# Experts' outputs scaled by their gates on ScalarE into SBUF, then added to the users' rows by VectorE once a slot

## The chip, the cores and the metric

The kernel runs on one core of one Trainium2 chip, as one launch. The metric is the device time of that launch in microseconds. Engines are called as in the profile: PE is TensorE (PEld its weight loads), ACT is ScalarE, DVE is VectorE, POOL is GpSimd and SP is SyncE.

## The reference

Two layers follow each other on 10,000 rows of 128 columns: a graph layer over a dense adjacency matrix, and a feed-forward layer with four experts, of which two are chosen for each row by a graph attention over some 500,000 edges.

```python
x = x + relu(adj @ (item_feat @ W_item.T + b_item) + layernorm(x) @ W_user.T + b_user)
y = layernorm(x)
scores = mean_over_heads(layernorm(gat(y @ W_gat, edge_index)))      # 4 scores a row
topk_s, topk_i = top_k(scores, 2);  w = softmax(topk_s)
for e in range(4):
    g = where(topk_i == e, w, 0).sum(-1)                             # the gate of expert e
    out = out + g[:, None] * (gelu(y @ W1[e] + b1[e]) @ W2[e] + b2[e])
x = x + out
```

## The kernel before

A **first pass** multiplies the adjacency matrix, writes the new rows `x` to DRAM (`x1_dram`), and sorts the edges. A **second pass**, the one that the change touches, does the attention and the experts.

The second pass cuts the rows into 20 batches (`NB`) of 512 rows, which are 4 blocks (`UB`) of 128; the last batch has 272 rows in 3 blocks. Each engine runs its own hand-ordered list, `body(i)` for i from 0 to 22, and the lists meet only at semaphores. In one body, a slot of the pipeline, lie

- the edges of batch i: PE's `spread_as` (L1352, called `rows(tri, heads)` in the body) writes one of four PSUM banks, and DVE's `maxima` (L1683, called `highest(tri)`) reduces it. There are 8 groups `tri` of 4 heads, 32 such pairs in a body, and a bank is written again only when its maximum is taken. `top` closes the batch, and PE's `spread_am` of the next body needs it;
- the softmax of the edges of batch i-1: DVE `logits`, ACT `weights` (Exp), DVE `payload`, then ACT `cut` and DVE `residue` by turns (three cuts, two residues), then PE `gather_sum` and DVE `sums`. The GpSimd queue gathers the rows for them, up to four batches ahead;
- the experts' first layer of batch i-1: PE `layer1` (L1383, `first(f)`, f from 0 to 7), ACT `gelu` (L1538, `activate(f)`). There is one PSUM bank `hid`, so the matmul f waits for the Gelu f-1;
- the experts' second layer of batch i-3 (`LAG`): PE `layer2` (L1394), called as `second(b, front)` and `second(b, back)` for block b. There is one bank `experts` of 4 x 128 columns, so block b waits until block b-1 has been read. Only the last two batches have four more banks. DVE's `combine(i, b)` (L1749) reads the bank and adds it to the rows `x1u`, one expert after the other.

Every second body, from body 3 on, has the gates of two batches: `gate_ranks` and `gate_shares` on DVE in odd bodies, `gate_variance` at the end of even ones, with ACT's `deviation` and `gates` between.

ACT copies the turned one-hots (`copied`), writes their masks (`masked`), and copies `asT` (`copy_turned`). Its list and those of PE and DVE are strictly in order: what stands behind a wait waits too. PE's order in the second half of a body is

```python
second(0, front); rows(4, (0,)); second(0, back); rows(4, (1, 2)); first(4); rows(4, (3,))
rows(5, (0, 1, 2)); second(1, front); rows(5, (3,)); second(1, back); rows(6, (0,)); first(5)
gather_sum(i - 1); rows(6, (1, 2)); second(2, front); rows(6, (3,)); turn_as(i + 1); rows(7, (0,))
first(6); rows(7, (1, 2)); second(2, back); rows(7, (3,)); first(7); second(3, front); second(3, back)
```

SP's queue does, for each batch, `lanes(i)` (the one-hots' input of DVE's `hots(i)`), `store(i - 4)` and `ffn_rows(i)`, in this order; a store waits for the semaphore of `combine`.

Of the kernel before, what the change touches and what calls it, by code (L numbers as in the profile page):

```python
# [5 lines left out]
ALU = mybir.AluOpType  # L6
# [6 lines left out]
P = 128  # L13
# [63 lines left out]
def adj_ffn_kernel(nc, x, adj, item_feat, W_item, b_item, W_user, b_user, W_gat, att_src, att_dst, b_gat,  # L77
                   ln_gamma, ln_beta, W1, b1, W2, b2, edge_index, out):
    N, D = x.shape
# [66 lines left out]
    with ExitStack() as ctx:  # L146
# [983 lines left out]
        with two:  # L1130
# [40 lines left out]
            b2_parts = tsb("b2_parts", [PARTS, EXP * D], BF16)  # L1171
            yTu = tsb("yTu", [P, 2, BATCH])
            x1u = tsb("x1u", [P, NX, UB, D])
            hidden = tsb("hidden", [P, NHB, NF, BATCH])
            bg = tsb("bg", [P, HE])
            gamma = tsb("gamma", [P, HE])
# [67 lines left out]
            s_hid = sem("hidden_multiplied")  # L1244
            s_gelu = sem("hidden_activated")
            s_ex = sem("experts_multiplied")
            s_comb = sem("experts_combined")
            s_outst = [sem(f"out_stored{k}") for k in range(NX)]
            s_dve = sem("vector_step")

# [15 lines left out]
            @block.sync  # L1266
            def _(sp):
                sp.dma_start(nodes[:, :, :], table.rearrange("(b p) c -> p b c", p=P)).then_inc(s_in, 16)
                sp.dma_start(last_row[:, :], table[N - 1, :].partition_broadcast(P)).then_inc(s_in, 16)

                def lanes(i):
                    if i >= 2:
                        sp.wait_ge(s_hotT, i - 1)
                    sp.dma_start(lane_bc[:, i % 2, :], lanes_dram[i * UB:(i + 1) * UB, :].rearrange("b c -> (b c)")
                                 .partition_broadcast(P)).then_inc(s_bc[i % 2], 16)

                def ffn_rows(i):
                    if i >= 2:
                        sp.wait_ge(s_hid, (i - 1) * NF)
                    sp.dma_start(yTu[:, i % 2, :], yT_dram[i]).then_inc(s_y2[i % 2], 16)  # L1280
                    if i >= NX:
                        sp.wait_ge(s_outst[i % NX], i // NX * 16)
                    sp.dma_start(x1u[:, i % NX, :, :], x1_dram[i * BATCH:(i + 1) * BATCH, :].rearrange(
                        "(t p) f -> p t f", p=P)).then_inc(s_x2[i % NX], 16)

                def store(i):
                    sp.wait_ge(s_comb, i * UB + blocks_of(i))
                    at, n = i * BATCH, LAST_ROWS if i == NB - 1 else BATCH
                    whole, over = divmod(n, P)
                    sp.dma_start(out[at:at + whole * P, :].rearrange("(t p) f -> p t f", p=P),  # L1290
                                 x1u[:, i % NX, 0:whole, :]).then_inc(s_outst[i % NX], 16)
                    if over:
                        sp.dma_start(out[at + whole * P:at + n, :], x1u[0:over, i % NX, whole, :]
                                     ).then_inc(s_outst[i % NX], 16)

                lanes(0)
                sp.dma_start(w1_sb[:, :, :], W1.rearrange("e f c -> f e c")).then_inc(s_w1, 16)
                with nc.allow_non_contiguous_dma(reason="1024 biases, once"):
                    sp.dma_start(b1_sb[:, :, :], b1.rearrange("e (k f) -> f e k", f=P)).then_inc(s_w1, 16)
                sp.dma_start(b2_row[:, :], b2.rearrange("e f -> (e f)").unsqueeze(0)).then_inc(s_b2r, 16)  # L1300
                for t, a in ((bg, b_gat), (gamma, ln_gamma), (beta, ln_beta)):
                    sp.dma_start(t[:, :], a.partition_broadcast(P)).then_inc(s_norm, 16)
                ffn_rows(0)
                sp.dma_start(w2_sb[:, :, :, :], W2.rearrange("e (k f) c -> f e k c", f=P)).then_inc(s_w2, 16)
                for i in range(1, NB):
                    lanes(i)
                    if i >= NX:
                        store(i - NX)
                    ffn_rows(i)
                for i in range(NB - NX, NB):  # L1310
                    store(i)
                for k in range(NX):
                    over = 16 if k == (NB - 1) % NX and LAST_ROWS % P else 0
                    sp.wait_ge(s_outst[k], (NB - k + NX - 1) // NX * 16 + over)
# [14 lines left out]
            def _(pe):  # L1329
# [64 lines left out]
                def layer2(i, b, experts):  # L1394

                    n = i * UB + b
                    if experts[0] == 0:
                        if b == 0:
                            pe.wait_ge(s_gelu, (i + 1) * NF)
                        if n >= 1:  # L1400
                            pe.wait_ge(s_comb, bank_before(n))
                        if n == SPARE_FROM:
                            pe.wait_ge(s_mx, NB * MX)
                        nc.tensor.matmul(bank_of(n)[:, :, :], onesb[:, :], b2_parts[:, :], start=True, stop=False,  # L1404
                                         skip_group_check=True)
                    for e in experts:
                        for k in range(HALVES):
                            mm = nc.tensor.matmul(bank_of(n)[:, e, :], hidden[:, i % NHB, e * HALVES + k, b * P:(b + 1) * P],  # L1408
                                                  w2_sb[:, e, k, :], start=False, stop=(k == HALVES - 1),
                                                  skip_group_check=True)  # L1410
                    if experts[-1] == EXP - 1:
                        mm.then_inc(s_ex, 1)
# [79 lines left out]
            def _(act):  # L1492
# [45 lines left out]
                def gelu(i, f):  # L1538
                    act.wait_ge(s_hid, i * NF + f + 1)
                    if f == 0 and i >= NHB:  # L1540
# [2 lines left out]
                    nc.scalar.activation(hidden[:, i % NHB, f, 0:cols_of(i)], hid_ps[:, 0:cols_of(i)], ACT.Gelu,  # L1543
                                         bias=b1_sb[:, e, k:k + 1]).then_inc(s_gelu, 1)

                def body(i):
                    now, ahead, behind = i < NB, i + 1 < NB, 1 <= i <= NB
                    group, coming = group_of(i), group_of(i + 1)

                    def activate(f):  # L1550
                        if behind:
# [26 lines left out]
                    parted(1)  # L1578
                    parted(2)
                    activate(4)  # L1580
                    masked(0)
                    activate(5)
                    masked(1)
                    if ahead:
                        copy_turned(i + 1)
                    activate(6)
                    activate(7)
                    masked(2)
                    if coming is not None:
                        deviation(coming)  # L1590

# [12 lines left out]
            def _(dve):  # L1604
# [136 lines left out]
                def gate_shares(g):  # L1741
                    dve.wait_ge(s_ged, g + 1)
                    link(v.scalar_tensor_tensor(out=gexp[:, :, :], in0=order[:, :, :], scalar=1.5, in1=gexp[:, :, :],
                                                op0=ALU.is_lt, op1=ALU.mult))
                    link(v.tensor_reduce(col[:, 1, :], gexp[:, :, :], AX_X, ALU.add))
                    link(v.reciprocal(col[:, 2, :], col[:, 1, :]))
                    link(v.tensor_tensor(gate[:, :, :], gexp[:, :, :], wide(col[:, 2, :], EXP), ALU.mult))

                def combine(i, b):  # L1749

                    if b == 0:
                        dve.wait_ge(s_x2[i % NX], (i // NX + 1) * 16)
                    dve.wait_ge(s_ex, i * UB + b + 1)
                    for e in range(EXP):
                        ins = v.scalar_tensor_tensor(out=x1u[:, i % NX, b, :], in0=bank_of(i * UB + b)[:, e, :],  # L1755
                                                     scalar=gate[:, i % PAIR * UB + b, e:e + 1], in1=x1u[:, i % NX, b, :],
                                                     op0=ALU.mult, op1=ALU.add)
                        if e < EXP - 1:
                            link(ins)
                        else:  # L1760
                            ins.then_inc(s_comb, 1)
# [30 lines left out]

                def body(i):
                    j = i - LAG
                    blocks = blocks_of(j) if j >= 0 else 0
                    now, ahead, behind = i < NB, i + 1 < NB, 1 <= i <= NB
                    group, coming = group_of(i), group_of(i + 1)

                    def highest(tri):
                        if now:  # L1800
                            maxima(i, tri)

                    def gated(b):
                        if b < blocks:
                            combine(j, b)

                    highest(0)
                    if group is not None:
# [2 lines left out]
                        logits(i - 1)  # L1811
                    highest(1)
                    highest(2)
                    if behind:
                        payload(i - 1)
                    highest(3)
# [4 lines left out]
                    highest(4)  # L1821
                    if behind:
                        residue(i - 1, 2)
                    gated(0)
                    if ahead:
                        hots(i + 1)
                    highest(5)
                    if ahead:
                        sources(i + 1)
                    gated(1)  # L1830
                    highest(6)
                    if behind:
                        sums(i - 1)
                    highest(7)
                    gated(2)
                    if now:
                        top(i)
                    if coming is not None:
                        gate_variance(coming)
                    gated(3)  # L1840

                hots(0)
                constants()
# [338 lines left out]
```

## Time and profile before

| | |
|---|---|
| median of 3 runs | 2656.41 us (2655.9 to 2659.03) |
| the profiled execution: its time, its span | 2656.15 us, 2654.3 us |
| busy in the span: PE, DVE, ACT, POOL | 86%, 76%, 40%, 39% |
| second pass: PE, DVE, ACT from about 1868 us on | 7 to 8, 8, 4 tenths |
| busy time of DVE on `combine` (L1755, 296 + 20 instructions) | 103.4 + 7.0 us |

The profile is one execution. Busy shares are means over two passes with different limits, so the second pass is read by itself: times are given from the start of the span, and an idle time stands in brackets with the instruction that ended it.

### The profile page before, as it was taken

The page shows a single profiled execution, that of the slowest core. Times are in us where ns is not written, and L with a number is a line of the kernel's source. Part 1 is how long each engine was busy: PE and PEld are TensorE (multiplying, and loading weights), DVE is VectorE, ACT ScalarE, POOL GpSimd, SP SyncE. Part 2 cuts the span into 40 slices and gives each one's busy share as a digit, 9 for nine tenths or more (in the row PEclk, how much of TensorE's full clock was granted, in tenths as well). Part 3 has the DMA queues.
Part 4 walks back from the last instruction along what each step waited for, and adds up shares of the span by engine and source line. Part 5 has one row for each costly group of instructions (what it writes and reads, how often), then busy time and mean ns, then how long its engine had stood idle before and what let it go on. Part 6 is the DMA issues. An engine that isn't in the chain of part 4 may idle for free. (4 is left out here: it accounts for less than half of the span.)

```text
span 2654.3 us, 35640 instructions
## 1 busy us (share of the span) xinstructions
PE 2283.2 (86%) x10080; PEld 1276.1 (48%) x10080; DVE 2025.2 (76%) x3564; ACT 1062.1 (40%) x2939; POOL 1039.0 (39%) x1007
## 2 busy tenths in 40 slices
PE   4498999899899999999999999993477887877877
PEld 4133333334343446555556556573235554555545
DVE  8699999999898975555555555542578888888885
ACT  3101111111111126666657566583244444444442
POOL 6300000000000047776776761003777777666400
PEclk9699999999999999999999999996679988888898
DMA  6699999999999999999999999955122222221210
GB/s 132 167 263 267 263 260 261 252 273 275 252 285 259 280 281 237 221 245 222 218 236 234 219 223 253 211 138 114 10 50 58 42 50 58 57 54 36 55 37 15
DMA packets 872051, 468.79 MB, mean 177 GB/s; under 512 B 83233, under 2 KB 863601, under 8 KB 871362
## 3 DMA queue, kind: packets, MB, share of 16 engines
q1 hardware_dynamic: 444386, 246.59, 39.3%
q10 hardware_dynamic: 396192, 211.20, 34.5%
q0 software_dynamic: 31296, 8.92, 3.5%
q8 instruction: 77, 1.26, 0.2%
q14 instruction: 100, 0.82, 0.1%
HBM read 449.33 MB, written 17.20 MB: 176 GB/s over the span
## 5 line engine op out<-in xcount | busy, mean ns | idle before, releaser
L806 PE MATMUL acc<-turned,h_items 128*128 128x512 f32 (+1 forms) x3120 | 1393.7, 595 | 64.8 <-DVE turned L1058 63.4
L1058 DVE STREAM_TRANSPOSE turned<-raw 128x2048 f32<-128x2048 f32 (+3 forms) x360 | 876.1, 2434 | 302.1 <-PE acc L806 232.8
L806 PEld LDWEIGHTS acc<-turned,h_items 128*128 128x128 f32 x3120 | 576.3, 193 | 743.5 <-issue 571.5
L719 POOL DMA_INDIRECT edge_lists<-pay,slot x480 | 471.3, 982 | 919.7 <-DVEq L373 751.3
L1323 POOL DMA_INDIRECT gath<-node_table,source x480 | 494.2, 1030 | 180.5 <-issue 144.2
L924 ACT ACTIVATE side_lane<-iota_lane,lane_edge 128x128 bf16<-128x128 bf16 x1472 | 443.0, 387 | 149.3 <-DVE turned L1058 80.8
L1688 DVE CUSTOM_DVE_ANT_0 junk<-as_rows,maskT 128x384 bf16<-128x384 f32 x640 | 323.3, 553 | 71.7 <-PE as_rows L1359 66.8
L767 PEld LDWEIGHTS hist_ps<-side_lane,hot_blk 128*80 128x80 bf16 x1472 | 240.4, 238 | 73.2 <-issue 69.1
L767 PE MATMUL hist_ps<-side_lane,hot_blk 128*80 128x128 bf16 x1472 | 228.0, 301 | 6.5 <-ACT side_lane L924 6.5
L1359 PE MATMUL as_rows<-asT,part_sel 96*128 96x384 bf16 x640 | 192.3, 367 | 46.5 <-DVE mx L1688 43.9
L1391 PE MATMUL hid<-yTu,w_sb 128*128 128x512 f32 (+1 forms) x320 | 196.4, 699 | 19.3 <-ACT hidden L1543 17.3
L1543 ACT ACTIVATE hidden<-hid,b_sb 128x512 f32<-128x512 f32 (+1 forms) x160 | 108.1, 676 | 184.0 <-PE hid L1391 183.4
L1408 PE MATMUL experts<-w_sb,hidden 128*128 128x128 f32 x1184 | 171.8, 294 | 0.0
L1408 PEld LDWEIGHTS experts<-w_sb,hidden 128*128 128x128 f32 x1184 | 156.1, 204 | 19.4 <-issue 17.4
L1025 DVE TENSOR_TENSOR hot_blk<-blk_bf,iota_tail 128x640 bf16<-128x640 bf16 x184 | 84.7, 461 | 97.8 <-PE hist_ps L767 97.8
L1359 PEld LDWEIGHTS as_rows<-asT,part_sel 96*128 96x128 bf16 x640 | 65.0, 107 | 147.6 <-issue 130.1
L1755 DVE SCALAR_TENSOR_TENSOR x1u<-experts,gate,x1u 128x128 f32<-128x128 f32 x296 | 103.4, 349 | 18.0 <-PE experts L1408 9.6
L867 ACT ACTIVATE ignored<-xt 128x128 bf16<-128x128 f32 x80 | 23.6, 296 | 172.0 <-issue 96.6
L1404 PE MATMUL experts<-b_parts,onesb 3*128 3x512 bf16 x74 | 29.1, 393 | 70.8 <-DVE x1u L1755 69.1
L886 ACT ACTIVATE u<-xt,shift,rdev 128x128 f32<-128x128 f32 x80 | 33.0, 483 | 137.5 <-DVE shift L1008 137.5
L728 POOL DMA_DIRECT2D edge_lanes<-bufB x1 | 0.5, 532 | 217.3 <-DVE bufB L1079 217.3
L1391 PEld LDWEIGHTS hid<-yTu,w_sb 128*128 128x128 f32 x320 | 63.3, 222 | 38.2 <-ACT hidden L1543 33.1
(269 smaller groups left out, 1858.9 us busy)
## 6 DMA issues: line engine op xcount, KB each, us to landing
raw<-in_adj_dram SPq DMA_DIRECT2D x456, 256.0 KB
raw<-in_adj_dram ACTq DMA_DIRECT2D x456, 256.0 KB
raw<-in_adj_dram ACTq DMA_DIRECT2D x228, 320.0 KB
raw<-in_adj_dram SPq DMA_DIRECT2D x228, 320.0 KB
lane_bc<-edge_lanes SPq DMA_DIRECT2D x20, 768.0 KB, 4.8
edge_lists<-pay,slot POOLq DMA_INDIRECT x480
gath<-node_table,source POOLq DMA_INDIRECT x480, 2.5
x_rows<-x ACTq DMA_DIRECT2D x20, 256.0 KB, 4.6
```

Source lines behind the costliest of these rows:

```text
L719: nc.gpsimd.indirect_dma_start(lists, bass.IndirectOffsetOnAxis(ap=slot[:, j:j + 1], axis=0), pay[:, j:j + 1], None, bounds_check=NBLK * C ...
L767: mm = nc.tensor.matmul(hist_ps[:, :], hot_blk[:, idx % 2, :, j], side_lane[:, (g0 + idx) % NSIDE, j, :], start=False, stop=False, skip_gr ...
L806: mm = nc.tensor.matmul(acc[par][:, 0:cols], h_items[:, COFF[c] + b, :], t[:, 0:cols // 32, b, :], start=False, stop=False, skip_group_che ...
L924: ins = nc.scalar.activation(side_lane[:, g % NSIDE, j, :], iota_lane[:, :], ACT.Sign, bias=lane_edge[:, g * HG + j:g * HG + j + 1])
L1058: v.transpose(turned[:, c % NT, 0:n].rearrange("p (g w) -> p g w", g=groups), span[:, 0:groups, piece * nb * 32:(piece + 1) * nb * 32]).th ...
L1323: nc.gpsimd.indirect_dma_start(gath[:, i % NG, t, :], None, table, bass.IndirectOffsetOnAxis(ap=source[:, n:n + 1], axis=0), bounds_check= ...
L1359: nc.tensor.matmul(as_ps[h][:, 0:TRI * P], part_sel[:, tri, h, :], asT[:, i % 2, :], start=True, stop=True).then_inc(s_as, 1)
L1391: nc.tensor.matmul(hid_ps[:, 0:cols_of(i)], w1_sb[:, e, k * P:(k + 1) * P], yTu[:, i % 2, 0:cols_of(i)], start=True, stop=True).then_inc(s ...
L1408: mm = nc.tensor.matmul(bank_of(n)[:, e, :], hidden[:, i % NHB, e * HALVES + k, b * P:(b + 1) * P], w2_sb[:, e, k, :], start=False, stop=( ...
L1543: nc.scalar.activation(hidden[:, i % NHB, f, 0:cols_of(i)], hid_ps[:, 0:cols_of(i)], ACT.Gelu, bias=b1_sb[:, e, k:k + 1]).then_inc(s_gelu, 1)
L1688: v.tensor_tensor_reduce(out=junk[:, h, :], in0=as_ps[n % NAS][:, 0:TRI * P], in1=maskT[:, i % 2, tri * TRI:(tri + 1) * TRI, :].rearrange( ...
L1755: ins = v.scalar_tensor_tensor(out=x1u[:, i % NX, b, :], in0=bank_of(i * UB + b)[:, e, :], scalar=gate[:, i % PAIR * UB + b, e:e + 1], in1 ...
```

## The change

ACT gets a function `scale(i, b)`. It multiplies the four experts of a block by their gates, four activations from the PSUM bank into a new SBUF buffer `scaled` of one batch, and it is this that frees the bank for PE. ACT calls it for the four blocks at four places of its list. DVE's `combine` is no longer called for each block but once a body, for the batch of the body before, between `highest(2)` and `payload`: four additions of up to 512 columns. In the last body a second call adds the last batch. The store waits for the new semaphore, `gate_shares` signals ACT, and `masked(2)` moves ahead of `activate(7)`.

```diff
+            scaled = tsb("scaled", [P, EXP, UB, D])
...
                 def store(i):
-                    sp.wait_ge(s_comb, i * UB + blocks_of(i))
+                    sp.wait_ge(s_comb, i + 1)
...
                         if n >= 1:
-                            pe.wait_ge(s_comb, bank_before(n))
+                            pe.wait_ge(s_scaled, bank_before(n))
...
+                def scale(i, b):
+                    if b == 0:
+                        act.wait_ge(s_gate, i // PAIR + 1)
+                        if i >= 1:
+                            act.wait_ge(s_comb, i)
+                    act.wait_ge(s_ex, i * UB + b + 1)
+                    for e in range(EXP):
+                        ins = nc.scalar.activation(scaled[:, e, b, :], bank_of(i * UB + b)[:, e, :], ACT.Copy,
+                                                   scale=gate[:, i % PAIR * UB + b, e:e + 1])
+                    ins.then_inc(s_scaled, 1)
...
                     activate(4)
+                    gated(0)
                     masked(0)
                     activate(5)
+                    gated(1)
                     masked(1)
                     if ahead:
                         copy_turned(i + 1)
                     activate(6)
+                    gated(2)
+                    masked(2)
                     activate(7)
-                    masked(2)
+                    gated(3)
...
-                def combine(i, b):
-                    if b == 0:
-                        dve.wait_ge(s_x2[i % NX], (i // NX + 1) * 16)
-                    dve.wait_ge(s_ex, i * UB + b + 1)
+                def combine(i):
+                    n = blocks_of(i)
+                    dve.wait_ge(s_x2[i % NX], (i // NX + 1) * 16)
+                    dve.wait_ge(s_scaled, i * UB + n)
+                    mine = x1u[:, i % NX, 0:n, :]
                     for e in range(EXP):
-                        ins = v.scalar_tensor_tensor(out=x1u[:, i % NX, b, :], in0=bank_of(i * UB + b)[:, e, :],
-                                                     scalar=gate[:, i % PAIR * UB + b, e:e + 1], in1=x1u[:, i % NX, b, :],
-                                                     op0=ALU.mult, op1=ALU.add)
+                        ins = v.tensor_tensor(mine, mine, scaled[:, e, 0:n, :], ALU.add)
...
                     highest(1)
                     highest(2)
+                    if j >= 1:
+                        combine(j - 1)
                     if behind:
                         payload(i - 1)
...
                     if behind:
                         residue(i - 1, 2)
-                    gated(0)
                     if ahead:
                         hots(i + 1)
                     highest(5)
                     if ahead:
                         sources(i + 1)
-                    gated(1)
                     highest(6)
                     if behind:
                         sums(i - 1)
                     highest(7)
-                    gated(2)
                     if now:
                         top(i)
                     if coming is not None:
                         gate_variance(coming)
-                    gated(3)
+                    if i == LAST:
+                        combine(j)
```

## Rows read from the trace of the kernel before

**Rows 1.** Windows, bodies 9 and 10: length, PE, PEld, DVE, ACT, POOL busy, clock, DMA.

```profile
2193.88:2231.96 38.08, 29.06 (x207) 18.98 (x208) 32.61 (x128) 16.58 (x23) 29.43 (x29) 0.87 0.24 52
2231.96:2268.92 36.96, 29.69 (x278) 19.35 (x274) 31.64 (x122) 18.80 (x24) 28.42 (x29) 0.95 0.24 53
```

**Rows 2.** Waits of the second pass: who waited for whom, total, times, longest.

```profile
PE experts L1404 <- DVE x1u L1755: 69.1, 45, 2.2
```

**Rows 3.** The page's costliest groups: busy us, mean ns of one, idle before.

```profile
L924 ACT ACTIVATE side_lane<-iota_lane,lane_edge 128x128 bf16<-128x128 bf16 x1472 | 443.0, 387 | 149.3 <-DVE turned L1058 80.8
...
L1755 DVE SCALAR_TENSOR_TENSOR x1u<-experts,gate,x1u 128x128 f32<-128x128 f32 x296 | 103.4, 349 | 18.0 <-PE experts L1408 9.6
...
L886 ACT ACTIVATE u<-xt,shift,rdev 128x128 f32<-128x128 f32 x80 | 33.0, 483 | 137.5 <-DVE shift L1008 137.5
```

**Rows 4.** Groups by line, second pass.

```profile
L1369 PE MATMUL am_rows_and_sums<-am_cut,hotT 128*128 128x8 bf16 x1440 | 39.3, 166 | 2.9 <-DVE am_cut L1619 2.9
...
L1670 DVE TENSOR_TENSOR pay_res<-pay_e,pay_cut 128x480 f32<-128x480 f32 x20 | 13.1, 654 | 2.7 <-ACT pay_cut L1513 2.7
```

**Rows 5.** Timeline of DVE, body 9: start, length, instruction, count, idle time before.

```profile
2205.39 0.56 DVE L1688 CUSTOM_DVE_ANT_0 junk<-as_rows,maskT 128x384 bf16<-128x384 f32 x1 [2.52 <-PE as_rows L1359]
...
2205.87 0.20 DVE L1651 COPY pay_e<-weight 128x96 f32<-128x96 f32 x1
...
2213.41 0.65 DVE L1670 TENSOR_TENSOR pay_res<-pay_res,pay_cut 128x480 f32<-128x480 f32 x1
2213.98 1.50 DVE L1755 SCALAR_TENSOR_TENSOR x1u<-experts,gate,x1u 128x128 f32<-128x128 f32 x4
2215.39 1.01 DVE L1634 TENSOR_SCALAR hotT<-lane_bc,lane_col 128x3072 bf16<-128x3072 bf16 x1
...
2218.43 0.56 DVE L1688 CUSTOM_DVE_ANT_0 junk<-as_rows,maskT 128x384 bf16<-128x384 f32 x1 [0.60 <-PE as_rows L1359]
...
2223.39 0.56 DVE L1688 CUSTOM_DVE_ANT_0 junk<-as_rows,maskT 128x384 bf16<-128x384 f32 x1 [0.31 <-PE as_rows L1359]
```

**Rows 6.** Timeline of DVE, body 10.

```profile
2241.71 0.20 DVE L1651 COPY pay_e<-weight 128x96 f32<-128x96 f32 x1
...
2252.74 0.55 DVE L1688 CUSTOM_DVE_ANT_0 junk<-as_rows,maskT 128x384 bf16<-128x384 f32 x1
```

**Rows 7.** Timeline of ACT, body 9: the third cut and the Gelu behind it.

```profile
2214.09 0.60 ACT L1513 ACTIVATE pay_cut<-pay_res 128x480 bf16<-128x480 f32 x1 [3.21 <-DVE pay_res L1670]
2214.60 0.67 ACT L1543 ACTIVATE hidden<-hid,b_sb 128x512 f32<-128x512 f32 x1
```

**Rows 8.** Timeline of PE, bodies 9 and 10.

```profile
2215.53 0.53 PE L1404 MATMUL experts<-b_parts,onesb 3*128 3x512 bf16 x1 [2.16 <-DVE x1u L1755]
...
2219.50 0.33 PE L1359 MATMUL as_rows<-asT,part_sel 96*128 96x384 bf16 x1
...
2232.73 1.10 PE L1391 MATMUL hid<-yTu,w_sb 128*128 128x512 f32 x2
...
2250.52 0.39 PE L1404 MATMUL experts<-b_parts,onesb 3*128 3x512 bf16 x1 [2.16 <-DVE x1u L1755]
...
2251.83 0.33 PE L1359 MATMUL as_rows<-asT,part_sel 96*128 96x384 bf16 x1
...
2252.89 0.33 PE L1359 MATMUL as_rows<-asT,part_sel 96*128 96x384 bf16 x1
```

**Rows 9.** Windows behind two stalls of PE; the clock is the third figure from the end.

```profile
2215.64:2219.05 3.41, 3.41 (x15) 2.99 (x15) 2.81 (x10) 1.06 (x1) 2.80 (x3) 0.50 0.14 11
...
2250.60:2253.90 3.30, 3.30 (x21) 2.50 (x22) 3.23 (x12) 1.06 (x1) 2.69 (x3) 1.00 0.12 11
```

**Rows 10.** Timeline of SP's queue at the start of body 9.

```profile
2193.99 0.40 SPq L1290 DMA_DIRECT2D out_dram<-x1u  x1
...
2196.61 0.51 SPq L1274 DMA_DIRECT2D lane_bc<-edge_lanes  x1
```

**Rows 11.** The page's DMA issues: size, median us to landing.

```profile
lane_bc<-edge_lanes SPq DMA_DIRECT2D x20, 768.0 KB, 4.8
```

More of the change, by code:

```diff
@@ L1246, in adj_ffn_kernel @@
             s_ex = sem("experts_multiplied")
-            s_comb = sem("experts_combined")
+            s_gate = sem("gates_ready")
+            s_scaled = sem("experts_scaled")
+            s_comb = sem("experts_added")
             s_outst = [sem(f"out_stored{k}") for k in range(NX)]
@@ L1544, in gelu, with gated @@
                                          bias=b1_sb[:, e, k:k + 1]).then_inc(s_gelu, 1)
+                def scale(i, b):
[8 more added lines that the diff above has]
+                    ins.then_inc(s_scaled, 1)
                 def body(i):
+                    j = i - LAG
+                    blocks = blocks_of(j) if j >= 0 else 0
                     now, ahead, behind = i < NB, i + 1 < NB, 1 <= i <= NB
                     group, coming = group_of(i), group_of(i + 1)
+                    def gated(b):
+                        if b < blocks:
+                            scale(j, b)
                     def activate(f):
@@ L1746, in gate_shares @@
                     link(v.reciprocal(col[:, 2, :], col[:, 1, :]))
-                    link(v.tensor_tensor(gate[:, :, :], gexp[:, :, :], wide(col[:, 2, :], EXP), ALU.mult))
-                def combine(i, b):
-                    if b == 0:
-                        dve.wait_ge(s_x2[i % NX], (i // NX + 1) * 16)
-                    dve.wait_ge(s_ex, i * UB + b + 1)
+                    v.tensor_tensor(gate[:, :, :], gexp[:, :, :], wide(col[:, 2, :], EXP), ALU.mult
+                                    ).then_inc(s_gate, 1)
+                def combine(i):
[3 more added lines that the diff above has]
+                    mine = x1u[:, i % NX, 0:n, :]
                     for e in range(EXP):
-                        ins = v.scalar_tensor_tensor(out=x1u[:, i % NX, b, :], in0=bank_of(i * UB + b)[:, e, :],
-                                                     scalar=gate[:, i % PAIR * UB + b, e:e + 1], in1=x1u[:, i % NX, b, :],
-                                                     op0=ALU.mult, op1=ALU.add)
+                        ins = v.tensor_tensor(mine, mine, scaled[:, e, 0:n, :], ALU.add)
                         if e < EXP - 1:
@@ L1794, in body @@
                     j = i - LAG
-                    blocks = blocks_of(j) if j >= 0 else 0
                     now, ahead, behind = i < NB, i + 1 < NB, 1 <= i <= NB
@@ L1801, in highest @@
                             maxima(i, tri)
-                    def gated(b):
-                        if b < blocks:
-                            combine(j, b)
                     highest(0)
```

## The prediction

> **What bounds the kernel now.** I read the windows of two neighbouring bodies of the second pass first. Body 9 takes 38.1 us and body 10 takes 37.0; DVE is busy for 32.6 and 31.6 of them, PE for 29.1 and 29.7, ACT for 16.6 and 18.8 [rows 1]. So DVE is the fullest engine and ACT is half empty. The table of waits then shows what DVE's late reading costs PE: 69.1 us in 45 waits for the bank `experts` [rows 2]. The change is aimed at both.
>
> The timelines show what the shares hide: the engines take turns. Early in each body DVE stands still for the last pair of `highest(2)` (2.52 us in body 9 [rows 5]); PE could not write it, for its own list was held by `first(2)`, which waits for a Gelu that stands behind the Exp, a copy and a table load on ACT. From there DVE runs in a line: `payload`, two `highest`, two `residue`. On ACT, the third cut starts as soon as the second residue is there, and the Gelu of `first(4)` stands behind that cut [rows 7]. In the kernel before nothing that PE needs for the second layer hangs on this Gelu.
>
> **What the change takes from DVE, and what it adds.** A `combine` of one block is 1.41 us from its start to that of the next instruction (2213.98 to 2215.39 [rows 5]), so a body of four loses 5.7. An addition of 512 columns is priced by the residue's subtraction, 654 ns at 480 columns [rows 4]: 0.69, and 0.72 with the link, less at the end of the chain, so 2.8 for four. DVE's own work falls by 2.9 a body.
>
> A scaling is bounded by two rows of ACT of the same size: 387 ns with one operand of a value per row, 483 with two [rows 3]. It has one, so I take 387. The following instruction on ACT starts 0.09 before the end of the one ahead (2214.09 + 0.60 against 2214.60 [rows 7]), so a block is 4 x 0.387 - 3 x 0.09 = 1.28; by the other row it is 1.65. ACT gets 5.1 us a body and stays under 24 of 37: its load does not matter, its order does. By the Trainium skill (ScalarE: Activation LUTs, Rules for kernel authors) a multiplication belongs on VectorE, not on ScalarE; per instruction the two rows here differ little, 349 ns on DVE against 387 [rows 3].
>
> **Where the additions stand.** The one `combine` stands right behind the stall of `highest(2)`, ahead of `payload`. It does not fill the stall, it follows it, so its 2.8 us are added to the line payload, highest, residue, cut, Gelu.
>
> **Where the scalings stand.** `scale(0)` stands behind `activate(4)`, which stands behind the third cut; and PE may not start `second(1, front)` before `scale(0)`. So block 1 of the second layer now waits for the end of that line. From the start of `payload` to the last pair of `highest(5)`, which PE writes right behind `second(1, front)`:
>
> - before: 12.56 in body 9 (2205.87 to 2218.43 [rows 5]) and 11.03 in body 10 (2241.71 to 2252.74 [rows 6]);
> - after, body 9: additions 2.8; `payload` to the second residue 7.54 (2205.87 to 2213.41), of which I take off 0.5 for small waits for PE, which now gets ahead: 7.0; residue to cut 0.68; cut to Gelu 0.51; Gelu 0.58 until the scaling starts [rows 7]; `scale(0)` 1.28; hand-over 0.05; `second(1, front)` 1.31 (2250.52 to 2251.83 [rows 8]); the row matmul and hand-over 0.37. Sum 14.6, so 2.0 later;
> - after, body 10: the same without the 0.9 of `gate_shares`, 13.7, so 2.6 later.
>
> The same again a step on. `scale(1)` stands behind `activate(5)`, whose matmul stands behind `second(1, back)`. From one last pair to the next, before: 4.96 (2218.43 to 2223.39 [rows 5]). After: -0.2 (the pair's own latency), 0.9 for `second(1, back)`, 0.17, 1.1 for `first(5)`, 0.04, 0.58, 1.28, 0.05, 1.31 and 0.37, which is 5.6: 0.6 later. Here two `combine` are already gone from DVE's list, and it waits anyway.
>
> From there to the body's end DVE loses the other two, 2.8. But PE cannot start `second(3)` before `scale(2)`, and the next body's first pair stands behind it. I work out 6.8 us on PE from the end of `second(2, front)` to that pair (2.8, the scaling and its hand-overs 1.45, 2.2 for `second(3)` by the 2.37 of [rows 8], 0.33) against 6.0 of DVE, so an odd body waits some 0.7. An even body has `gate_variance` to cover that, but it pays for the one before: `first(0)`, which starts 0.77 into body 10 (2232.73 [rows 8], 2231.96 [rows 1]), stands behind `spread_am`, 39.3/20 = 1.97 us [rows 4], and now starts about 2.1 in. Through Exp and Gelu that is 1.3 later at the stall of `highest(2)`. In odd bodies `gate_ranks` hides it.
>
> Sum: odd bodies 2.0 + 0.6 - 2.8 + 0.7 = +0.5, even bodies 2.6 + 0.6 - 2.8 + 1.3 = +1.7; mean +1.1.
>
> **PE's clock.** PE now stands still for 3.3 us ahead of `second(1, front)`, by the walk, instead of 2.16. Behind that 2.16 the granted clock was at half, 1.2 of 2.4 GHz, in body 9 and full in body 10 [rows 9]; the same stretch of PE took 3.97 (2215.53 to 2219.50) and 2.37 (2250.52 to 2252.89 [rows 8]). The longer stall makes the slower case the likely one in each body: +1.6. If it is granted in full, nothing is added; if the later stalls cost another such stretch, 3.2.
>
> **SP's queue and POOL.** `store(i - 4)` is now released in the middle of body i instead of ahead of it, and the next `lanes` stands behind it: 2.62 later [rows 10], landing 4.8 after that [rows 11], so 7.4 behind the additions, where DVE reaches `hots` some 6.6 to 7.5 behind them. Up to 0.9 of waiting, under the cover of the wait for `second(1, front)`; without that cover it costs 0.9 in even bodies. The gathers lie up to four batches ahead, and later bodies ask for them later: nothing.
>
> **The ends.** Body 3 scales but does not add, near zero. At the end one buffer `scaled` makes the last batch's scaling wait for the additions of the batch before, and the last block pays a scaling and four short additions (1.28 + 2.3) instead of 1.41. I take +4, between 2 and 7.
>
> **Sum.** Bodies 4 to 19 are 16: 16 x (1.1 + 1.6) = 43, and 4 at the end. The profiled execution took 2656.15 (a span of 2654.3 and 1.9 around it), the median of the runs is 2656.41, so nothing is to be corrected: 2656 + 47 = **2703 us**.
>
> **The rivals.**
>
> - **DVE bounds the body, and the waits are absorbed.** It is the fullest engine, and it loses 2.9 a body and the waits of PE lose their cause. For it: 32 busy of 37 to 38 us [rows 1]. Against it: DVE's list waits for PE's pairs at the places above, and the walk shows these coming later. It would give 2656 - 16 x 2.9 - 4 + 4 = 2610. It decides if the line to `scale(0)` is some 2 us shorter than I add up (3.5 with the clock at half): DVE alone would come to the last pair of `highest(5)` that much earlier. By the Trainium skill (Perfetto Trace Analysis, Optimizing Scalar/DVE Operations) offloading to ScalarE may make sense where VectorE is saturated, and fewer, larger operations help; that is this rival, and the trace agrees with it on the busy shares alone.
> - **Gain and wait cancel.** The waits come, but PE's clock stays full and the small waits for PE that I left in fall away: 16 x 0 to 1.1, at 2656 to 2677.
> - **More than one new stall.** Scalings of 1.65 add 0.37 at each of two to three places, about 0.9 a body, and a second stretch at half clock 1.6: 2703 + 16 x 2.5 = 2743.
>
> **How the numbers follow.** This kernel's runs tell a change from none at about 0.2%, 5 us. Chances: the forecast, 2677 to 2730, 0.58; cancelled, 2651 to 2677, 0.15, of which half is within 0.2%; DVE-bound 0.14; more stalls 0.13. From these: faster 0.14, same 0.08, slower 0.78. The range leaves out the DVE-bound case and the end of the worst one: 2650 to 2738.
>
> **What would show it.** After, the wait of PE's bias matmul of the second layer for ACT, above all ahead of block 1, at 3 us; DVE's waits for `as_rows` well over the 2 to 4 us of a body now; the cut of the second residue some 3 us later from the body's start; `x1u` additions at 0.69 and scalings at 0.39 with no table load of their own; bodies of 39 to 41 us; half clock behind block 1 in most bodies. I am wrong if the bodies are under 37: then the line to `scale(0)` is covered, or shorter than I add up.

## The result, and the profile after

The changed kernel takes 2714.3 us (median of 4, 2712.0 to 2716.4) against 2657.0 before: a ratio of 1.0215 with a 95% interval of 1.0197 to 1.0232. It is slower by 57 us; 2703 had been forecast.

The page of the changed kernel, span and first part (busy us, share of the span, instructions):

```profile
span 2714.6 us, 35730 instructions
...
PE 2312.9 (85%) x10080; PEld 1294.8 (48%) x10080; DVE 1979.7 (73%) x3328; ACT 1145.1 (42%) x3255; POOL 1041.8 (38%) x1007
```

Windows of the changed kernel: bodies 9 and 10, which answer to [rows 1], and then bodies 5 to 18 together.

```profile
2214.68:2254.87 40.19, 29.93 (x178) 18.71 (x175) 29.97 (x116) 21.46 (x39) 23.74 (x23) 0.83 0.19 47
2254.87:2294.67 39.80, 31.75 (x314) 21.60 (x313) 29.81 (x110) 22.50 (x42) 25.83 (x26) 0.91 0.20 49
...
2052.51:2618.07 565.56, 436.32 (x3341) 283.04 (x3341) 417.47 (x1562) 305.70 (x547) 328.27 (x318) 0.87 0.20 47
```

The same 14 bodies before:

```profile
2046.48:2565.93 519.45, 414.15 (x3346) 268.91 (x3346) 447.93 (x1731) 247.03 (x323) 327.51 (x319) 0.89 0.22 51
```

VectorE was relieved, though by less than forecast: 447.93 us of work became 417.47, 2.2 a body for 2.9. Yet the 14 bodies are 46 us longer, 40.4 each instead of 37.1. The work went down and the waiting went up.

Waits of the changed kernel's second pass (who waited for whom, total, times, longest), to be held against [rows 2]:

```profile
DVE junk L1713 <- PE as_rows L1362: 153.2, 132, 3.3
...
PE experts L1407 <- ACT scaled L1557: 69.6, 54, 3.0
...
DVE hotT L1659 <- DMA lane_bc<-edge_lanes: 12.1, 10, 2.6
```

PE's wait for the bank is what it was, 69.6 us for 69.1; only the engine that it waits for is another. DVE's wait for PE's pairs has more than doubled; before it was

```profile
DVE junk L1688 <- PE as_rows L1359: 66.8, 70, 2.6
```

The timelines of body 9 show why. On ACT, `scale(0)` comes behind the third cut and the Gelu of `first(4)`:

```profile
2237.03 0.60 ACT L1516 ACTIVATE pay_cut<-pay_res 128x480 bf16<-128x480 f32 x1 [2.70 <-DVE pay_res L1695]
2237.54 0.67 ACT L1546 ACTIVATE hidden<-hid,b_sb 128x512 f32<-128x512 f32 x1
2238.11 1.14 ACT L1557 ACTIVATE scaled<-experts,gate 128x128 f32<-128x128 f32 x4
```

And PE stands still for it:

```profile
2231.84 0.32 PE L1362 MATMUL as_rows<-asT,part_sel 96*128 96x384 bf16 x1 [1.86 <-DVE mx L1713]
...
2239.30 0.60 PE L1407 MATMUL experts<-b_parts,onesb 3*128 3x512 bf16 x1 [2.98 <-ACT scaled L1557]
2239.83 2.08 PE L1411 MATMUL experts<-w_sb,hidden 128*128 128x128 f32 x8
2241.70 0.53 PE L1362 MATMUL as_rows<-asT,part_sel 96*128 96x384 bf16 x1
2242.02 1.92 PE L1411 MATMUL experts<-w_sb,hidden 128*128 128x128 f32 x8
```

The pair at 2241.70 is the one that DVE waits for, 2.55 us in this body (`2242.26` in DVE's timeline). The matmuls on both sides of it take 2.08 and 1.92 us instead of about 1.1, at half clock: a window over them, the clock being the third figure from the end:

```profile
2239.30:2243.72 4.42, 4.42 (x18) 3.87 (x19) 1.76 (x8) 0.89 (x1) 3.34 (x4) 0.50 0.09 8
```

The body can be cut at DVE's marks. The means below are over bodies 5 to 18 of each profiled execution, from the starts in DVE's timeline, in us. The third row holds `payload`, two groups of maxima, the two residues and `hots`; `highest(5)` and the others are four maxima each, one for every pair that PE writes.

| stretch of the body | before | changed | difference |
|---|---|---|---|
| start to the last pair of `highest(2)` | 10.31 | 10.62 | +0.31 |
| from there to `payload` (the additions) | 0.48 | 3.27 | +2.79 |
| `payload` to the first pair of `highest(5)` | 9.79 | 9.06 | -0.73 |
| first to last pair of `highest(5)` | 1.57 | 3.50 | +1.93 |
| to the last pair of `highest(6)` | 5.17 | 6.63 | +1.46 |
| to the last pair of `highest(7)` | 2.63 | 2.64 | 0 |
| to the next body | 7.16 | 4.68 | -2.48 |
| body | 37.10 | 40.40 | +3.29 |

The gain from the removed `combine` work shows in the third row and in the last but one; the additions and the two waits for PE take more than that back.

### The profile page after: what moved, and what is told of

The parts are those of the page before. It is cut to its first block and busy times, and to the rows that moved or that the text cites. A ratio compares the mean times of both kernels' runs of the same rounds, so it can differ in the third digit from the quotient of the medians.

```text
span 2714.6 us, 35730 instructions
## 1 busy us (share of the span) xinstructions
PE 2312.9 (85%) x10080; PEld 1294.8 (48%) x10080; DVE 1979.7 (73%) x3328; ACT 1145.1 (42%) x3255; POOL 1041.8 (38%) x1007
## 5 line engine op out<-in xcount | busy, mean ns | idle before, releaser
L1411 PE MATMUL experts<-w_sb,hidden 128*128 128x128 f32 x1184 | 191.9, 318 | 0.0
L1411 PEld LDWEIGHTS experts<-w_sb,hidden 128*128 128x128 f32 x1184 | 175.3, 225 | 21.4 <-issue 19.1
L1557 ACT ACTIVATE scaled<-experts,gate 128x128 f32<-128x128 f32 x296 | 84.3, 371 | 32.6 <-PE experts L1411 28.3
L1407 PE MATMUL experts<-b_parts,onesb 3*128 3x512 bf16 x74 | 30.8, 417 | 70.9 <-ACT scaled L1557 69.6
```

## The experiments

All are the changed kernel with one thing altered, save where it is said. "Before" was run beside each of them (2659.1 in the first four, 2656.8 in the last four). The changed kernel was not run again: its 2714.3 stands beside a "before" of 2657.0, so differences to it are uncertain by some 2 us. The theory is that of the prediction: a line of work, each piece waiting for the one ahead, runs through `payload`, the cuts, a Gelu and `scale(0)` to PE, and what stands on it counts in full. The rivals are the amount of work, the clock alone, and the late load of the lanes. The shift of `masked(2)`, a small part of the change, was not tried by itself; all runs here except "The additions alone" keep it, the fastest too.

**The additions ahead of the stall.**

```diff
+                    if j >= 1:
+                        combine(j - 1)
                     highest(2)
-                    if j >= 1:
-                        combine(j - 1)
```

> The changed kernel with the one call of the additions moved ahead of highest(2), into the time in which VectorE stands still for the last pair of highest(2). Theory of the line (the additions' 2.8 us stand on the line from the stall to the Gelu that the first scaling stands behind): nearly all of 2.8 us a body is covered by the stall of 2.5 us in odd bodies and by two of 0.9 and 1.5 in even ones, so 2.3 to 2.8 less a body over 16 bodies, 37 to 45 us less: 2670 to 2677. Rival, the place does not matter since the following waits for TensorE only grow by what is saved: 2705 to 2714. Rival, the late release of the lanes' load costs the time: the store comes 2.8 us earlier here too, but only 12 us of waiting are there to be saved in all.

2670.1 us, ratio to before 1.0036 (1.0022 to 1.0050), 44 less than the changed kernel: the theory of the line. DVE's timeline of body 9 in this run, around the additions, has no wait left at `highest(2)`:

```profile
2205.26 2.86 DVE L1782 TENSOR_TENSOR x1u<-x1u,scaled 128x512 f32<-128x512 f32 x4
2208.04 0.55 DVE L1713 CUSTOM_DVE_ANT_0 junk<-as_rows,maskT 128x384 bf16<-128x384 f32 x1
...
2209.95 0.21 DVE L1676 COPY pay_e<-weight 128x96 f32<-128x96 f32 x1
```

Its mean body is 37.49. The stretch from `highest(2)` to `payload` is back at 0.48, and the start of the body grew by 0.17 only (10.62 to 10.79). So the same 2.8 us of the same work on the same engine cost all of their length at one place and next to nothing ahead of one call of `highest`, four maxima earlier.

**The scaling ahead of the cut.** On ScalarE:

```diff
                     parted(1)
+                    gated(0)
                     parted(2)
                     activate(4)
-                    gated(0)
```

> The changed kernel with the scaling of block 0 moved on ScalarE ahead of the third cut, so that it no longer stands behind that cut and the Gelu of first(4). Theory of the line: second(1, front) can start when TensorE comes to it, the wait of 2.6 to 3.0 us and the half clock behind it go away; the last pair of highest(5) comes 0.8 to 3 us earlier and that of highest(6) another 1: 2 to 4 us less a body, 2650 to 2682. Rival, the loss is the additions' place and the clock alone: under 10 us less, 2704 to 2714.

2639.5 us, ratio 0.9932 (0.9916 to 0.9949): 75 less than the changed kernel, more than was expected, and faster than before. ACT's timeline of body 9 in this run:

```profile
2207.51 0.60 ACT L1516 ACTIVATE pay_cut<-pay_res 128x480 bf16<-128x480 f32 x1 [2.25 <-DVE pay_res L1695]
2208.30 1.14 ACT L1557 ACTIVATE scaled<-experts,gate 128x128 f32<-128x128 f32 x4 [0.19 <-DVE gate L1772]
2210.80 0.60 ACT L1516 ACTIVATE pay_cut<-pay_res 128x480 bf16<-128x480 f32 x1 [1.35 <-DVE pay_res L1695]
2211.31 0.67 ACT L1546 ACTIVATE hidden<-hid,b_sb 128x512 f32<-128x512 f32 x1
```

and PE's:

```profile
2210.04 0.39 PE L1407 MATMUL experts<-b_parts,onesb 3*128 3x512 bf16 x1
2210.36 1.16 PE L1411 MATMUL experts<-w_sb,hidden 128*128 128x128 f32 x8
```

The scaling fills a time in which ACT had stood still for the residue, and block 1 starts with no wait. `highest(5)` is at 1.43, its own length, the next stretch at 4.09 instead of 6.63, and the body at 35.93. The clock over bodies 5 to 18 is 0.93 instead of 0.87. The expectation had 1 us for the second place, and it gave 2.5 (6.63 to 4.09). The fourth experiment, which changes the clock behind the stall and little else, gets 0.97 there; the rest of the 2.5 is not taken apart.

**The lanes ahead of the store.** On SyncE's queue:

```diff
+                lanes(1)
                 for i in range(1, NB):
-                    lanes(i)
+                    if i + 1 < NB:
+                        lanes(i + 1)
```

> The changed kernel with only the order of SyncE's queue changed: the load of the lanes of the next batch is issued ahead of the store, not behind it. VectorE waited 12.1 us in 10 waits for that load. If that wait is covered by the wait for the last pair of highest(5), as forecast: 0 to 5 us less, 2709 to 2714. If it is on the path: 10 to 13 less, 2701 to 2704.

2709.8 us, ratio 1.0192 (1.0175 to 1.0209): 4.6 less than the changed kernel, in the range of the covered case though at its upper end. No wait for the load is left, and the mean body is 39.99, 0.4 shorter; most of that is in even bodies (40.33 to 39.69). The stretch ahead of `highest(5)` shrinks by 0.94 (9.06 to 8.12), and the wait inside it grows by 0.69 (3.50 to 4.19): DVE comes earlier to a pair that PE has not written yet.

**The clock kept.** On TensorE, between `rows(5, (0, 1, 2))` and `second(1, front)`:

```diff
+                    if now and blocks > 1:
+                        pe.wait_ge(s_htc, (i + 1) * NTP)
+                        for t in range(UT):
+                            nc.tensor.transpose(turn_ps[:, t % TP8 * P:(t % TP8 + 1) * P], hotT[:, i % 2, t, :], identb[:, :])
                     second(1, front)
```

> The changed kernel with 24 transposes added on TensorE in the stall ahead of second(1, front), into a bank that is free then; their result is not used. They take 1.85 us at full clock of a stall of 2.6 to 3.0. If the half clock behind that stall costs what the prediction took, 1.6 us a body, it goes away: 2688 to 2700. If the clock costs little: 2710 to 2720. If the stall is shorter than the transposes, the time grows.

2682.6 us, ratio 1.0092 (1.0068 to 1.0116): 32 less than the changed kernel, with 24 more instructions in the body. The matmuls behind the stall run at full rate in most bodies, here in body 9 after a rest of the stall of 1.63:

```profile
2224.22 0.38 PE L1407 MATMUL experts<-b_parts,onesb 3*128 3x512 bf16 x1 [1.63 <-ACT scaled L1561]
2224.54 1.16 PE L1411 MATMUL experts<-w_sb,hidden 128*128 128x128 f32 x8
2225.53 0.33 PE L1362 MATMUL as_rows<-asT,part_sel 96*128 96x384 bf16 x1
2225.70 1.05 PE L1411 MATMUL experts<-w_sb,hidden 128*128 128x128 f32 x8
```

A window over the matmuls behind the stall (the clock is again third from the end):

```profile
2224.22:2227.60 3.38, 3.38 (x21) 2.57 (x22) 2.75 (x13) 0.89 (x1) 2.59 (x3) 1.00 0.13 10
```

Over the 3 us from the start of each bias matmul behind this stall, the mean clock of bodies 5 to 18 is 0.91; it was 0.52 in the changed kernel. The mean body is 38.25, so the half clock is worth some 2.15 a body, more than the 1.6 taken: 0.93 of it in `highest(5)` (3.50 to 2.57) and 0.97 in the stretch behind (6.63 to 5.66). The gain and that of the scaling's place are not to be added: where PE doesn't wait, there is no stall to fill.

**All edits.** The first three edits of this section together, and the scaling of block 1 ahead of the Gelu of `first(5)`:

```diff
                     masked(0)
-                    activate(5)
                     gated(1)
+                    activate(5)
```

> The changed kernel with the edits of the three runs that were faster than it put together (additions ahead of highest(2), scaling of block 0 ahead of the third cut, lanes ahead of the store), and the scaling of block 1 ahead of the Gelu of first(5). Theory of the line: on top of the run with the scaling ahead of the cut (2639 us, 35.9 us a body) the additions leave the line too, 2 to 2.8 us a body, and the scaling of block 1 gives up to 0.5: 2590 to 2610. Rival, with the line gone another thing bounds the body, VectorE's own work or the gathers (some 32 us a batch): 2610 to 2640.

2584.5 us, ratio 0.9722 (0.9706 to 0.9738): 130 less than the changed kernel and 72 less than before, and below the 2590 to 2610 that were expected. The mean body is 32.75. DVE's waits in it, from 2000 to 2500 us:

```profile
DVE as_cut L1642 <- DMA gath<-node_table,source: 17.5, 8, 3.2
DVE junk L1715 <- PE as_rows L1364: 14.5, 33, 0.8
```

PE is all but no wait any more, and the gathers of POOL's queue now cost DVE more than PE does. So the work that was taken from DVE is worth its time after all, once neither the additions nor the scalings stand on the line.

**One block at a time.** The additions undone to four of 128 columns for each block at the old places of VectorE's list, the scalings left where the change put them:

```diff
-                    if j >= 1:
-                        combine(j - 1)
...
                         residue(i - 1, 2)
+                    gated(0)
                     if ahead:
                         hots(i + 1)
...
+                    gated(1)
                     highest(6)
```

(and `gated(2)` behind `highest(7)`, `gated(3)` at the body's end, as before the change).

> The changed kernel with the scalings left where they are, but the additions undone to one block at a time at the old places of VectorE's list, four additions of 128 columns behind each block's scaling. Theory of the line: nothing stands ahead of payload any more, but VectorE itself now waits at each block for a scaling that stands behind the third cut and a Gelu; by the rows the first of these waits is some 2.8 us and the second about as long, so it is no faster than the changed kernel by much: 2690 to 2730. Rival, that the grouping into one call a body is what costs the time: back to about 2656.

2704.6 us, ratio 1.0169 (1.0151 to 1.0187). The grouping by itself is not the cause: without it the kernel is nearly as slow, by other waits. In bodies 5 to 18 DVE itself stands for the scalings:

```profile
DVE x1u L1782 <- ACT scaled L1557: 64.9, 28, 3.0
```

**The additions alone.** The kernel before, with four additions of 512 columns on a spare buffer between `highest(2)` and `payload` of bodies 4 to 19:

```diff
                     highest(2)
+                    if now and j >= 1:
+                        for _ in range(EXP):
+                            link(v.tensor_tensor(idle_sum[:, :], idle_sum[:, :], idle_add[:, :], ALU.add))
```

> The kernel before with nothing changed but four additions of 512 columns on a spare buffer put between highest(2) and payload in bodies 4 to 19; their result is not used. This is the additions' place alone, with no work taken away. Theory of the line: 1.8 to 2.8 us a body, since small waits for TensorE behind payload absorb up to 1 us of them: 2685 to 2701. Rival, the stalls later in the body absorb them: under 2670.

2713.2 us, ratio 1.0209 (1.0191 to 1.0228): 56 more, 3.5 a body, beyond the upper end. DVE's timeline of body 9:

```profile
2225.22 0.56 DVE L1690 CUSTOM_DVE_ANT_0 junk<-as_rows,maskT 128x384 bf16<-128x384 f32 x1 [2.51 <-PE as_rows L1361]
2225.70 2.87 DVE L1818 TENSOR_TENSOR idle_sum<-idle_sum,idle_add 128x512 f32<-128x512 f32 x4
2228.60 0.21 DVE L1653 COPY pay_e<-weight 128x96 f32<-128x96 f32 x1
```

They stand behind the stall, 2.90 from start to start. Nothing absorbed them, and the last pair of `highest(6)` comes 0.65 later still (5.17 to 5.82), with the clock over these bodies at 0.87 for 0.89.

This kernel is as slow as the changed one by a chance of two sums: it does the old `combine` on DVE besides the additions, but no scaling stands on its line. The run with the scaling ahead of the cut has the additions at the same place and scalings on ACT in place of the old `combine`, with no wait of PE ahead of block 1. Bodies 5 to 18 of that run and of this one:

```profile
2043.84:2546.87 503.03, 407.05 (x3350) 259.41 (x3348) 413.90 (x1562) 307.41 (x547) 336.05 (x324) 0.93 0.22 53
2051.12:2619.76 568.64, 436.47 (x3346) 281.45 (x3346) 488.93 (x1786) 247.51 (x323) 325.78 (x315) 0.87 0.19 47
```

Here the transfer from DVE to ACT took 5.4 us a body from DVE and 4.7 from the body. So VectorE's work does count where nothing takes its gain back; how much of the 4.7 is the work, and how much PE's waits for the bank and the clock, these runs do not separate.

**Two buffers.** The run with all edits, with `scaled` for two batches:

> The run with all four edits, with two buffers of scaled outputs instead of one, so that the last batch's scalings need not wait for the additions of the batch before. If that wait is a part of what the end of the kernel lost: 2 to 4 us less than the run with all four edits. If not, no difference.

2579.6 us, ratio 0.9704 (0.9688 to 0.9720), 4.9 less than with one buffer, more than the 2 to 4 expected. In the two profiled executions only 1.3 of that lies behind the start of body 19 (78.4 to 77.1 up to the last addition); the first pass, which is the same code, differs by 1.9, and bodies 5 to 18 by 2.5. How much the second buffer gives stays open.

## Why the prediction was right, and where it missed

**The line.** Right in its course, some 0.5 too short. The additions take 2.79 a body on it, for 2.8. From `payload` to the last pair of `highest(5)` the prediction had 2.0 and 2.6 more. Of its 1.6 for the half clock some 1.2 falls ahead of that pair (2.90 us from bias matmul to maximum in body 9 before, against 1.31 + 0.37 in the walk), so 3.5 in the mean; the table has 2.79 - 0.73 + 1.93 = 4.0. Moving either piece off the line gives 44 and 75 us back, and putting the additions on it in the kernel before costs 56.

**The prices.** Of the changed kernel, groups by line (busy us, mean ns of one):

```profile
L1557 ACT ACTIVATE scaled<-experts,gate 128x128 f32<-128x128 f32 x296 | 84.3, 371 | 32.6 <-PE experts L1411 28.3 <-DVE gate L1772 4.3
...
L1782 DVE TENSOR_TENSOR x1u<-x1u,scaled 128x512 f32<-128x512 f32 (+1 forms) x80 | 54.7, 684 | 9.9 <-ACT scaled L1557 7.8
```

An addition is 691 ns in the median, for 0.69. A scaling is 371 ns for 387, and a block 1.14 for 1.28: a little over-sized, no table load. VectorE's relief was over-sized too, 2.9 a body for 2.2 of busy time.

**The second scaling and the body's end.** To the last pair of `highest(6)` 0.6 had been worked out, and the rest of the half clock, 0.4, on top; it is +1.46, and the experiment that keeps the clock shows 0.97 of the clock in this stretch. From there to the next body -2.8 and a wait of 0.7 in odd bodies: -2.48, and DVE waits 0.86 at the start of body 10.

**The start of an even body.** Over-sized: 1.3 later at the stall of `highest(2)` had been forecast; it is 0.6 in even bodies (9.10 to 9.71).

**PE's clock.** The forecast was one stretch at half clock a body, 1.6 us. The filled stall gives 2.15. A stall had not been counted: the additions delay `highest(3)` too, so PE waits 1.86 and 2.30 us in bodies 9 and 10 ahead of `second(0, back)`, 1.72 in the mean of bodies 5 to 18. Before, and with the additions ahead of `highest(2)`, this wait is 0. The wait in body 10 was followed by `first(4)` at half rate:

```profile
2270.21 0.32 PE L1362 MATMUL as_rows<-asT,part_sel 96*128 96x384 bf16 x1 [2.30 <-DVE mx L1713]
2270.37 1.05 PE L1411 MATMUL experts<-w_sb,hidden 128*128 128x128 f32 x8
2271.26 0.78 PE L1362 MATMUL as_rows<-asT,part_sel 96*128 96x384 bf16 x2
2271.83 1.91 PE L1394 MATMUL hid<-yTu,w_sb 128*128 128x512 f32 x2
```

The prediction put the half clock down to the longer stall ahead of `second(1, front)`. That stall is 2.91 us in the mean, for 3.3. The means of bodies 5 to 18 bear the reason out only in part:

| run | wait ahead of `second(0, back)` | wait ahead of `second(1, front)` | clock of the 3 us behind it |
|---|---|---|---|
| before | 0 | 2.15 | 0.82 |
| changed | 1.72 | 2.91 | 0.52 |
| additions ahead of the stall | 0 | 2.97 | 0.60 |
| additions alone | 1.98 | 2.03 | 0.61 |

The longer stall alone goes with a lower clock (third line), but so does the other stall with the old wait behind it (last line). The half clock came as forecast; how much of it each stall brings stays open.

**The sum.** 2.7 a body had been forecast, 3.29 is measured over 14 bodies. Some 0.4 of the 0.6 between them is the choice of the example: bodies 9 and 10 last 37.5 in the mean, all of bodies 5 to 18 37.1. Most of that is body 9, one of three of the 14 with almost all of the half clock at the very place that the walk passes; 37.5 + 2.7 is 40.2, near the 40.4 measured. That the rest is so small is partly luck: the start of even bodies was 0.35 too high in the mean of both kinds of body, the second scaling with its share of the clock some 0.45 too low. The end was right: from the last pair of body 19 to the last addition or `combine` 49.7 us became 53.9, +4.2 for 4. Of the 60 us between the two spans 3.8 lie in the first pass (1868.0 and 1871.8 to the first pair). In the other kernels, whose first pass is the same, this time is 1864.9 to 1870.9, so by this it is spread rather than the change's.

**SP's queue.** Right in the main, but not for nothing: up to 0.9 of waiting a body had been forecast, under cover. DVE waited 12.1 us in 10 waits for the lanes, 2.6 at the longest; taking that away gave 4.6, so most of it was covered.

**The rivals.** That VectorE bounds the body fell for this change: it had 2.2 us less to do in each body, and the body grew. By the Trainium skill (Perfetto Trace Analysis, Optimizing Scalar/DVE Operations) moving work to ScalarE may help where VectorE is saturated; the run with all edits agrees, 72 us below the kernel before, and the changed kernel does not, since there the moved work stands behind other work. The case with more stalls than one was partly there, by the stall ahead of `second(0, back)`, but not by slow scalings.

## What to carry to other kernels

With engines that keep strict order, first find for each piece that is moved what stands ahead of it on its new engine, and who waits behind it; the busy shares come after. Here work put ahead of a stall was nearly free, the same work right behind it cost its whole length, and such places decided between 2714 and 2584 us with the same instructions in another order. These prices are this kernel's, where the additions were about as long as the stall. A walk through one body should be made from a body as long as the mean one.

## What had not been expected of the hardware

Filling a stall of TensorE with 24 transposes whose result nobody reads had been expected to give 14 to 26 us; it gave 32. The matmuls behind the stall, in body 9, then ran at the granted clock of 1.00 rather than 0.50, 1.16 us for eight rather than 2.08. And a scaling that reads the PSUM bank `experts`, 371 ns, was a little shorter than the activation of the same size on SBUF (387 ns, there in bf16). The last 20 scalings, which read other banks of PSUM, took 422 in the median, so that PSUM is the quicker source is not shown.
